# One list of passes, eight cross and then eight self, with a new order inside a step, in the prologue and in the drain

### What is the reference?

```python
x = x + xattn(layernorm(x), ctx, ctx)      # softmax(QK'/4, causal) V Wo + bo
x = x + attn(layernorm(x))                 # four bitlinear projections:
#   bitlinear(x, w, g) = round8(rmsnorm(x, g)) @ ternary(w).T
h = layernorm(x)                           # gate, top 2 of 8
x = x + sum_k gate_k * (gelu(h @ w1[e_k] + b1) @ w2[e_k] + b2)
```

### Which lines change?

The list becomes eight cross passes and then eight self passes. Inside a step, before a self pass the transposes, the query and key products and the key blocks of that pass come earlier on TensorE and ScalarE. The self output is rounded on VectorE in step i+1, as the last thing of the step (before: i+2), and projected in step i+2 (before: i+3). The constants of the two norms and the dequantisation factors go from VectorE to GpSimd; all four ternary clips are on VectorE (before: two on GpSimd). In the prologue the folded bias is made in step 0, the weight sums in step 1 and the weight scales in step 2 (before: sums in 0, scales and bias in 1). The expert weights load in other steps, and the 1 MB broadcast of `b2` gets its own buffer and is issued with the first loads, not behind the store of the rows. Some small buffers share memory. The diff, cut to its core (renamed buffers, and the definitions that only moved, are left out):

```diff
 
-ITEMS = ([("cross", t) for t in range(4)]
-         + [item for u in range(4) for item in (("own", u), ("cross", u + 4))]
-         + [("own", u) for u in range(4, T)])
+ITEMS = [("cross", t) for t in range(T)] + [("own", u) for u in range(T)]
 LAST = len(ITEMS)
 CROSS_AT = [ITEMS.index(("cross", t)) for t in range(T)]
 OWN_AT = [ITEMS.index(("own", t)) for t in range(T)]
 
-GAINS_AT = [2, 3, 5, 7, 9, 11, 12, 13]
+GAINS_AT = [i - 2 for i in OWN_AT]
+
+QUANT_AT = [i + 1 for i in OWN_AT]
+ADD_AT = [q + 1 for q in QUANT_AT]
+STEPS = ADD_AT[-1] + 2
+
+EXPERT_AT = [1, 3, 4, 6, 7, 9, 10, 12]
...
-        b2_row = xr[:].rearrange("p t r -> p (t r)")[:, 0:E * D].rearrange("p (e d) -> p e d", e=E)
+        b2_row = sb("b2_row", [P, E, D])
...
-            sp.wait_ge(wclip_high_ready, 4)
+            sp.dma_start(b2_row[:], b2.partition_broadcast(P)).then_inc(b2_ready, 16)
+
+            sp.wait_ge(wclip_ready, 8)
             sp.dma_start(w2_sb[:, E - 1], w2[E - 1].rearrange("(c p) d -> p c d", p=P)).then_inc(w_ready, 16)
...
-
-            sp.wait_ge(rows_stored, 16)
-            sp.dma_start(b2_row, b2.partition_broadcast(P)).then_inc(b2_ready, 16)
...
 
-            def ternary_clip(w):
-                pool.wait_ge(wrounded, w + 1)
-                v = wraw[:, w].rearrange("p k d -> p (k d)")
-                pool.tensor_scalar(v, v, -ROUND, -1.0, ALU.add, ALU.max).then_inc(wclip_ready, 1)
-                pool.wait_ge(wclip_ready, 2 * w + 1)
-                pool.tensor_scalar(wround[:, w], v, 1.0, None, ALU.min).then_inc(wclip_ready, 1)
...
 
+            def second_root(t):
+
+                pool.wait_ge(cross.mv_done, t + 1)
+                pool.tensor_scalar(ve[:, 1, t:t + 1], mv[:, 1, t, 1:2], 1.0 + RMS_EPS, LN_EPS * RMS_EPS,
+                                   ALU.mult, ALU.add).then_inc(ln1_ve, 1)
+                inverse_root(rboth[:, 0, t:t + 1], ve[:, 1, t:t + 1], ((ln1_ve, t + 1),), ln1_r)
...
+            def own_dequant(u):
+
+                pool.wait_ge(both1, 1)
+                pool.wait_ge(own.amax_ready, 2 * u + 2)
+                if u >= 2:
+                    pool.wait_ge(st.exp_done, 2 * OWN_AT[u - 2] + 2)
+                    pool.wait_ge(own.k_ready, u - 1)
+                    pool.wait_ge(st.vbd_ready, OWN_AT[u - 2] + 1)
+                pool.tensor_tensor(deq[:, u % 2], amax[:], wfac[:], ALU.mult).then_inc(own.deq_ready, 1)
...
             def step(i):
...
                 if (t := item(i - 2, "cross")) is not None:
-                    inverse_root(rboth[:, 0, t:t + 1], ve[:, 1, t:t + 1], ((ln1_ve, t + 1),), ln1_r)
+                    second_root(t)
...
                 if (u := item(i + 2, "own")) is not None:
                     own_round(u)
-                if (u := item(i - 3, "own")) is not None:
-                    inverse_root(r2[:, :, u:u + 1], ve[:, 2:4, u:u + 1], ((ln2_ve, u + 1),), ln2_r)
+                    own_dequant(u)
+                if i - 1 in ADD_AT:
+                    third_root(ADD_AT.index(i - 1))
 
...
-            for i in range(3, LAST + 3):
+            for i in range(2, STEPS):
                 step(i)
...
+            def value_bias():
...
                 last.then_inc(bo_total, 1)
+
+            def weight_sums():
+
                 pe.wait_ge(wabs_ready, 2)
                 pe.matmul(bank_o[:, 0:4], ones[:], wabs[:], start=True, stop=True).then_inc(wtot_done, 1)
...
             def step(i):
+                before_own = item(i + 1, "own") is not None
+                adds = ADD_AT.index(i) if i in ADD_AT else None
                 if i < LAST:
                     scores_first(i)
                 if 1 <= i <= LAST:
                     probs_transposes(i - 1, 0)
                 if i < LAST:
                     scores_second(i)
+                if before_own:
+                    if i == OWN_AT[0] - 1:
+                        ternary_transposes(0, bank_k)
+                        pe.wait_ge(st.vbd_ready, i + 1)
+                        ternary_transposes(1, bank_v)
+                    front(i + 1)
                 if 1 <= i <= LAST:
                     probs_transposes(i - 1, 1)
-                if i == OWN_AT[0] - 1:
-                    ternary_transposes(0, bank_k)
-                    pe.wait_ge(st.vbd_ready, i + 1)
-                    ternary_transposes(1, bank_v)
-                front(i + 1)
-                if (u := item(i - 3, "own")) is not None:
-                    own_out_transposes(u)
+                if not before_own:
+                    front(i + 1)
+                if before_own:
+                    if i == OWN_AT[0] - 1:
+                        pe.wait_ge(wtr_copied, 2)
+                    own_queries_keys(i + 1)
+                if adds is not None:
+                    own_out_transposes(adds)
                 if 1 <= i <= LAST:
                     if i == 1:
+                        pe.wait_ge(bo_folded, 1)
+                    if i == 2:
                         pe.wait_ge(wscale_ready, 1)
-                        pe.wait_ge(bo_folded, 1)
                     values(i - 1)
-                if i == OWN_AT[0] - 1:
-                    pe.wait_ge(wtr_copied, 2)
+                if before_own:
+                    own_key_transposes(item(i + 1, "own"))
+                    own_values(i + 1)
                 if item(i + 1, "cross") is not None:
                     cross_queries_keys(i + 1)
-                if item(i + 1, "own") is not None:
-                    own_queries_keys(i + 1)
-                if (u := item(i - 3, "own")) is not None:
-                    own_out(u)
                 if item(i - 1, "cross") is not None:
                     cross_out_transposes(i - 1)
                 if item(i + 1, "cross") is not None:
                     cross_values(i + 1)
-                if (u := item(i + 1, "own")) is not None:
-                    own_key_transposes(u)
-                    own_values(i + 1)
                 if (t := item(i - 1, "cross")) is not None:
                     cross_out(t)
+                if adds is not None:
+                    own_out(adds)
...
             step(0)
+            value_bias()
+            step(1)
             weight_sums()
-            for i in range(1, LAST + 3):
+            for i in range(2, STEPS):
                 step(i)
...
             def step(i):
                 t = item(i - 2, "cross")
+                added = ADD_AT.index(i - 1) if i - 1 in ADD_AT else None
                 if t is not None:
                     cross_residual(t)
+                if i == 2:
+                    ternary_scales()
+                    own_factors()
+                if added is not None:
+                    own_residual(added)
                 if (u := item(i + 1, "own")) is not None:
                     own_ints(u)
                 if t in (0, T - 1):
-                    second_norm(t)
+                    moments(cross, t, 1)
+                if i == OWN_AT[0] - 1:
+                    ternary_clip(2)
+                    ternary_clip(3)
                 if i < LAST:
                     shift(i)
                 if t is not None and t not in (0, T - 1):
-                    second_norm(t)
-                if i == 0:
-                    first_stats(3, T, x_ready)
-                    ternary_sums(0)
-                    ternary_sums(1)
-                if i == 1:
-                    ternary_scales()
-                    fold_bv()
-                    own_factors()
-                if i == OWN_AT[0] - 2:
-                    ternary_clip(2)
-                    ternary_clip(3)
+                    moments(cross, t, 1)
                 if i == OWN_AT[0] - 1:
                     ternary_columns(0, bank_k)
                     ternary_columns(1, bank_v)
+                if added is not None:
+                    moments(own, added, 2)
                 if 1 <= i <= LAST:
                     normalise(i - 1)
                 if (u := item(i - 1, "own")) is not None:
                     own_square(u)
                 if (u := item(i + 2, "own")) is not None:
                     own_scales(u)
-                if (u := item(i - 3, "own")) is not None:
-                    own_residual(u)
-                    third_norm(u)
-                if (u := item(i - 2, "own")) is not None:
-                    own_out_ints(u)
                 if item(i + 1, "cross") is not None:
                     cross_keys(i + 1)
                 if (t := item(i + 2, "cross")) is not None and t < 4:
                     cross_norm(t)
-
-            for i in range(LAST + 3):
+                if i in QUANT_AT:
+                    own_out_ints(QUANT_AT.index(i))
+                if i == 0:
+                    fold_bv()
+                    first_stats(3, T, x_ready)
+                if i == 1:
+                    ternary_sums(0)
+                    ternary_sums(1)
+                if i == 2:
+                    ternary_clip(0)
+                    ternary_clip(1)
+
+            for i in range(STEPS):
```

(103 more changed lines are left out.)

24 lines of the change are left out of this document (8 added, 16 removed).

### What does the profiler show before the change?

One profiled execution on the slowest core, in us unless ns is written; L12 is line 12 of the kernel. 1 busy time (PEld: TensorE's weight loads), 2 busy tenths in 40 slices (PEclk: granted clock), 3 DMA queues, 4 the chain that ended last, 5 costly groups with the idle time before them and its releaser, 6 DMA issues.

```text
span 413.5 us, 8067 instructions
## 1 busy us (share of the span) xinstructions
PE 338.0 (82%) x2469; PEld 245.2 (59%) x2470; DVE 203.2 (49%) x523; ACT 155.8 (38%) x425; POOL 138.7 (34%) x160
## 2 busy tenths in 40 slices
PE   3879889898788877329118999999999999999982
PEld 2648767576566555207104677677667667767762
DVE  2563768377876987665742333332332333333220
ACT  2326565647566577104402223322422322232240
POOL 4018654435553660210031222432332242243122
PEclk9966999689998699555557999999999999999998
DMA  7956660536143000000180021121021122113100
GB/s 233 227 192 218 214 207 14 204 116 204 37 170 103 0 2 3 2 0 0 52 284 16 16 47 23 26 39 26 16 38 28 26 29 40 26 18 41 22 5 0
DMA packets 23062, 30.68 MB, mean 74 GB/s; under 512 B 2774, under 2 KB 20124, under 8 KB 22908
## 3 DMA queue, kind: packets, MB, share of 16 engines
q10 hardware_dynamic: 10544, 16.78, 11.9%
q0 software_dynamic: 4416, 5.22, 7.6%
q1 hardware_dynamic: 8076, 8.34, 6.8%
HBM read 26.09 MB, written 5.14 MB: 76 GB/s over the span
## 4 chain that ended last, share of the span: by engine, by line
PE 60%; DVE 14%; issue 12%; POOL 8%; DMA 2%; ACT 2%; SPq 1%; POOLq 0%; ACTq 0%; DVEq 0%
PE score_banks L844 20%; PE bank_o L864 19%; PE bank_p L525 7%; PE score_banks L617 3%; PE bank_tr L525 2%; DVE rmax L920 2%; DVE probs L924 2%; POOL z L456 2%; PE bank_k L795 2%; POOL z L449 2%; PE bank_o L659 2%; POOL own_xn L442 1%; DMA wproj<-rows,source_i 1%; PE bank_p L676 1%; PE bank_v L559 1%
## 5 line engine op out<-in xcount | busy, mean ns | idle before, releaser
L1485 ACT ACTIVATE pT<-bank_p,bias_col 128x128 f32<-128x128 f32 x184 | 50.1, 384 | 127.1 <-PE bank_p L525 127.1
L844 PE MATMUL score_banks<-w_sb,wproj 128*128 x184 | 84.8, 604 | 0.9 <-DVE wproj L1267 0.7
L864 PE MATMUL bank_o<-w_sb,pT 128*128 x368 | 83.3, 379 | 1.1 <-ACT pT L1485 1.1
L514 POOL DMA_INDIRECT out<-wproj,target_i x23 | 36.4, 1582 | 121.7 <-DVE meta L1274 99.9
L864 PEld LDWEIGHTS bank_o<-w_sb,pT 128*128 128x128 f32 x368 | 68.2, 190 | 10.1 <-issue 1.8
L1262 DVE COPY probs<-score_banks 128x512 f32<-128x512 f32 x46 | 31.8, 691 | 55.0 <-PE score_banks L844 55.0
L844 PEld LDWEIGHTS score_banks<-w_sb,wproj 128*128 128x128 f32 x184 | 33.9, 194 | 35.7 <-issue 35.7
L525 PE MATMUL bank_p<-ident,probs 128*128 128x128 f32 x312 | 47.2, 288 | 2.1 <-DVE x_sb L1088 1.5
L1282 DVE TENSOR_TENSOR wproj<-bank_o,xr 128x256 f32<-128x256 f32 x23 | 9.8, 424 | 67.8 <-PE bank_o L864 67.8
L525 PEld LDWEIGHTS bank_p<-ident,probs 128*128 128x128 f32 x312 | 36.3, 145 | 10.9 <-issue 7.0
L920 DVE TENSOR_REDUCE rmax<-score_banks 128x16 f32<-128x1024 f32 x16 | 19.6, 1223 | 27.4 <-PE score_banks L617 27.4
(11 more groups left out here) (210 smaller groups left out, 456.3 us busy)
## 6 DMA issues: line engine op xcount, KB each, us to landing
w_sb<-in_L_ffn_w ACTq DMA_DIRECT2D x15, 1024.0 KB, 6.6
rows<-xr SPq DMA_DIRECT2D x1, 1056.0 KB, 5.5
ctx_sb<-in_ctx SPq DMA_DIRECT2D x16, 64.0 KB, 3.6
w_sb<-in_L_ffn_w SPq DMA_DIRECT2D x1, 1024.0 KB, 5.3
out<-x_sb SPq DMA_DIRECT2D x1, 1024.0 KB, 8.0
xr<-in_L_ffn_b SPq DMA_DIRECT2D x1, 1024.0 KB, 6.7
x_sb<-in_x SPq DMA_DIRECT2D x1, 640.0 KB, 6.2
wproj<-rows,source_i POOLq DMA_INDIRECT x23, 2.8
```

What stands on the lines that cost most here:

```text
L514: pool.indirect_dma_start(out_rows, bass.IndirectOffsetOnAxis(ap=target_i[:, j:j + 1], axis=0), y_sb[:, par, :], None, bounds_check=TOK - ...
L844: last = pe.matmul(bank_s[half][:, :], xgT[:, k, :], w1_sb[:, at(e, 1), k, half * 512:(half + 1) * 512].rearrange("p e f -> p (e f)"), sta ...
L864: last = pe.matmul(bank_o[:, 0:D], gT[:, c, :], w2_sb[:, at(e, 1), c, :].rearrange("p e d -> p (e d)"), start=(c == 0), stop=(c == FC - 1))
L1485: last = act.activation(gT[:, 4 * g + c, :], bank_p[g][:, c * P:(c + 1) * P], ACT.Gelu, bias=b1_col[:, bass.ds(e * FC + (4 * g + c), 1)])
```

### What were the times without the change?

| | |
|---|---|
| measured, median of 3 | 413.26 us |
| profiled execution, its own time | 415.3 us |
| its span | 413.5 us |
| busy: PE, DVE, ACT, POOL | 338.0, 203.2, 155.8, 138.7 us |
| first and last row maximum (steps 0 and 15) | 15.74 and 161.49 us |
| last third-norm root on GpSimd, then first gate norm on VectorE | 183.31 and 184.11 us |
| granted clock, 36-76 us | 0.91, 1.00, 1.00, 0.96 by 10 us |
| granted clock, 76-86 us and 146-166 us | 0.52 and 1.00 |
| VectorE work of one self pass | row maximum 1.26, shift 1.26, 8-bit copy 0.55, normalise 0.75, square 0.43, scales 1.30, output rounding 2.05, residual and moments 1.15: 8.75 us from start to start |
| VectorE work of one cross pass | 2.52 + 0.75 + keys 0.87 + residual and moments 1.15: 5.3 us |
| gathers of expert rows, median to landing | 2.8 us (23 of them) |

### Faster or slower?

Change in run time: +1.5%.

The change made the kernel slower: 420.87 us, the median of 4 runs (416.71 to 422.34), against 413.03 (411.84 to 414.28). The ratio is 1.015, with a 95% interval of 1.010 to 1.020. The medians of this document are over all executions of a kernel; the ratios leave out those that took over 1.5% longer than its fastest.

What follows compares the result with a forecast made beforehand. Self-pass steps were taken as bound by VectorE and GpSimd, cross steps by TensorE. Gains of 5 + 2 + 4 + 2 = 13 us gave about 400.5; it predicted 401 us, 8 times in 10 between 393 and 411.

Steps and rivals of the forecast that it cites:

- the prologue: First steps: with the folded bias in step 0 and the sums out of it, rmax of step 2 some 5 us earlier.
- the drain: Last row maximum to gate norms, 22.6 us before: rounding one step earlier takes one self output out, 4 us gained.
- the first expert gather: It took 5.54 us while the b2 broadcast moved, against a median of 2.8: 2 us gained.
- the second term: Steady steps: separated, cross near 8.9 us and self near 9.1; 13 x 9.0 = 117 against 119.5, 2 us gained at most.
- strongest way to the other side: Self steps in a row: chain serialises to 11 us a step, clock at half, 416 us; chance of slower 0.09.

Runs made afterwards that it cites:

- everything together: Changed kernel plus three VectorE and GpSimd edits, old TensorE and ScalarE order at the seam, thrown-away products at the seam and in each self step: 406.06 us, ratio 0.985.

### Why was the prediction wrong?

The forecast was 401 us, from four terms: 5 us gained in the prologue, 2 in the steady steps, 4 in the drain, 2 at the first expert gather. (413.3 less these 13 is 400.3, not the 400.5 written there.) The kernel took 420.9 us (ratio 1.015, interval 1.010 to 1.020).

**Three terms came out near their size.** The row maximum of pass 2 came 6.5 us earlier (35.42 for 41.96 us). How much of that is the folded bias and the moved sums is open: with only the list of passes changed it came 4.0 us earlier already (38.00 us), and with only the orders changed 8.2 us (33.81). The drain from the last row maximum to the gate norms took 19.2 us for 22.6, 3.4 us gained. One self output fewer stood in it, as forecast, though of the three before only the last two were 4.9 us apart, the first two 6.8. The first gather landed in 3.10 us for 5.54, 2.4 us gained, once the bias broadcast no longer ran beside it: with only the list changed, and the broadcast still there, it took 4.93 us.

**The step that failed was the second term,** "cross steps stay near 8.9 us of TensorE and self steps near 9.1 us". It multiplied steady costs by 13 steps and got 117 us; the trace shows 137.7. Of the 18.2 us lost against the kernel before, 15.0 lie in three steps around the change from cross to self passes: 12.7, 17.9 and 13.2 us. No term stood for this seam, the place where the ternary weights are transposed and copied and the first self pass is begun, although the diff reorders exactly that. The prediction's strongest way to the other side had named the half clock and a chain of waits, but as a property of all self steps at 11 us, which gave 416 us, and a chance of 0.09 that the kernel gets slower.

**The main cause is waits that the new orders put into the steps around that seam, and TensorE's fall to half clock there and in the self steps behind.** TensorE idles 2.5 us because the next keys stand on VectorE behind scales that wait 3.3 us for GpSimd, then 3.3 us because the ternary copies stand behind a shift that waits for transposes queued late on TensorE itself. From 95 to 120 us, behind these gaps, the granted clock is 0.50, and the next step takes 13.2 us, with TensorE busy nine tenths of it. Between 80 and 160 us the changed kernel spends 51 us at the lower of the two clock levels (1.2 and 2.4 GHz), the kernel before 16. With the work around the seam moved on VectorE, GpSimd and TensorE, and TensorE kept busy by thrown-away products, the kernel took 406.1 us (ratio 0.985, 0.980 to 0.990), 3.0% less than the changed one, with the list and the prologue and drain orders as changed. The three steps then took 30.3 us instead of 43.8. In a kernel in which only the two gaps were filled with thrown-away products, and every wait was left in place, they took 37.3 us. So by the traces some 6.5 of the 15.0 us lost there come back with the clock alone.

**Both parts count on their own.** Only moving work on VectorE and GpSimd (the keys ahead of the scales, two clips four steps earlier, a root behind the gains) gave 410.5 us, ratio 0.994 (0.989 to 1.000), 2.1% less. Which of those three moves did it was not tried apart. Only adding thrown-away matmuls, with no wait removed, gave 412.7 us, ratio 1.001 (0.997 to 1.005), 1.4% less: a kernel that does more work on its busiest engine is faster, at a granted clock of 1.00 from 128 to 155 us. A self step takes 8.8 us there, with VectorE busy 24.6 of 27 us, and 12.15 us at a clock of 0.50 in another variant, where both halves of the probabilities come first in every self step. So the forecast of 9.1 us for a self step was about right with the clock full, and it had no term for a clock at half.

**The share of the list is not settled.** The traces put less on it: with the list alone changed and the old orders kept, the same three steps took 33.4 us, 4.6 more than in the kernel before, where the changed kernel took 15.0 more. By time the list alone can be as bad as the whole change: 417.8 us, ratio 1.017 with a wide interval (1.002 to 1.031). The new orders cost without it: on the old list they took 424.5 us, ratio 1.030 (1.018 to 1.042), and the seam, now at step 3, shows the same idle 3.29 us and steps of 12.9, 15.9 and 11.3 us, 12.3 more than the same steps before. The two costs do not add up, since both together gave 1.015; why is open.

**One order alone is not the cause either.** In the changed kernel the shift waits for the second half of the probabilities. With the old order of the two halves in every self step, the step behind pass 7 fell from 17.9 to 11.6 us, but the kernel took 426.2 us, ratio 1.030 (1.013 to 1.047). From pass 10 on its steps took over 12 us with the clock at 0.50. Why the clock stayed there is not shown.

The Trainium skill, "TensorE: Matmul & The Clock Gate", section "HAM oscillation — how this bites in real kernels", tells of a kernel whose waits for transfers between bursts of matmuls bring the clock gate back, so that the next burst starts on the slow clock. This trace agrees, for waits on other engines: the clock is 1.00 from 40 to 80 us, the 16 score products right behind the first gap of 2.5 us took 1.13 us where those of the pass before took 0.67, and from 95 to 120 us, behind the second gap, the clock is 0.50.

**What stays open.** The old order of TensorE and ScalarE in the last cross step alone (418.0 us, ratio 1.014, 1.007 to 1.022) and thrown-away products in that step alone (417.0 us, ratio 1.014, 1.005 to 1.022) cannot be told from the changed kernel by time. In both, pass 9 came 7 to 10 us earlier and the clock fell again later. With everything together (406.1 us), the way from pass 2 to pass 15 took 122.0 us and not 117: steps 2 (11.4 us) and 7 (12.0 us) stood out. In step 2 TensorE waited 2.4 us for the queries, which stood on ScalarE behind the four rounding steps of the ternary weights (2.9 us); the changed kernel has the same wait. These 5 us are about what lies between 406 and the forecast 401, but the match is partly luck: pass 2 came 7.4 us earlier than before and not 5. Every step length here is from a single execution of its kernel, and executions of one kernel differ by several us.

### What carries over to other kernels?

Do not price a reordered pipeline by its steady steps alone: look for the step where one kind of pass hands over to the next, list for each engine what now stands in its queue ahead of work whose inputs are ready, and give that step a term of its own. A place in the queue that looks harmless becomes a wait for everything behind it: here keys whose inputs were ready stood behind scales that waited 3.3 us. Where a stage of TensorE has idle time, price it at both clock levels, since a gap can cost in the steps behind it as much as in itself: here the two gaps were 5.8 us together, and filling them, with every wait kept, brought pass 9 forward by 6.8 us.

### What did the runs show of the hardware?

The half clock does not need an idle engine to last. In the kernel with the old order of the two halves, TensorE was busy 20.6 of 24 us from 141 to 165 us, and the granted clock was 0.50 throughout. With thrown-away products, it was busy 20.8 of 27 us, less by share, and the clock was 1.00. The two shares do not measure the same work: the first window holds 192 matmuls (8 per us) and the second 300 (11 per us), and 16 score products take 1.13 us at the lower clock and 0.67 at full. Executions of one and the same kernel also differ by it: of the changed kernel, the one of 416.7 us had a mean granted clock of 0.902, the one of 422.3 us 0.879.
